# Routing prefix from two products of TensorE, with running sums on VectorE, placed behind the output product

### Which function is being tuned?

```python
uv = silu(xn @ uv_w.T)                      # u, v (256 each) and base (128)
kernel = square(relu((q @ k.T + w_rel[idx]) / sqrt_s))
x = x + x_norm * res_scale + (u * (kernel @ v)) @ o_w.T
probs = softmax(layernorm(x) @ Wr + br)     # 8 experts
scores, idx = top_k(probs, 2)
out = x + sum(scores * expert[idx](layernorm(x)))
```

### Which lines change?

VectorE keeps the running sums by tile: before_tile[t] holds, for each partition, the selections of all earlier batches and of the tiles before t. Three dependent additions of 128 x 8 fill tiles 1 to 3, behind the gating product; a fourth, in the positions, starts the next batch in the other half of the buffer. The reduction ssum and the sum selcum go. The prefix is then two products, and in the loop it is issued behind the output product.

```diff
             def prefix(b):
                 te.wait_ge(top_step, TOP * (b + 1))
                 nc.tensor.matmul(B_m[:, 0:T * NE], before_r[:, :], sel[:, :, :], start=True, stop=False)
-                for t in range(T - 1):
-                    nc.tensor.matmul(B_m[:, (t + 1) * NE:T * NE], ones_r[:, :],
-                                     sel[:, t, :].unsqueeze(1).broadcast_to([P, T - 1 - t, NE]),
-                                     start=False, stop=False, skip_group_check=True)
-                last = nc.tensor.matmul(B_m[:, 0:T * NE], ones_r[:, :], selcum[:, :].unsqueeze(1).broadcast_to([P, T, NE]),
-                                        start=False, stop=True)
-                last.then_inc(prefix_ps, 1)
+                nc.tensor.matmul(B_m[:, 0:T * NE], ones_r[:, :], before_tile[:, b % 2, :, :],
+                                 start=False, stop=True).then_inc(prefix_ps, 1)
...
-                if a < BATCH - 1:
-                    prefix(r)
-                else:
+                if a == BATCH - 1:
                     hidden(0)
                     hidden(1)
                 output(a)
+                if a < BATCH - 1:
+                    prefix(r)
             prefix(BATCH - 2)
...
+            def tiles_before(b, link):
+                for t in range(T - 1):
+                    link(tt(before_tile[:, b % 2, t + 1, :], before_tile[:, b % 2, t, :].bitcast(f32),
+                            sel[:, t, :].bitcast(f32), ALU.add))
...
             def positions(b, q):
...
-                link(red(ssum[:, :], sel[:, :, :].bitcast(f32).rearrange("p t e -> p e t"), AX, ALU.add))
...
-                link(tt(selcum[:, :], selcum[:, :].bitcast(f32), ssum[:, :], ALU.add), wait=False)
+                link(tt(before_tile[:, (b + 1) % 2, 0, :], before_tile[:, b % 2, T - 1, :].bitcast(f32),
+                        sel[:, T - 1, :].bitcast(f32), ALU.add), wait=False)
...
-                top(r)
+                tops = top(r)
                 gate(a, q)
+                tiles_before(r, tops)
...
                 if n == ROUTER_AT + 2:
-                    top(BATCH - 1)
+                    tiles_before(BATCH - 1, top(BATCH - 1))
```

More of the change, by code:

```diff
@@ L35 @@
 EPS = 1e-5
-POOL_A, POOL0, ROPE, SOFT, TOP, POS = 9, 22, 4, 10, 3, 6
+POOL_A, POOL0, ROPE, SOFT, TOP, POS = 9, 22, 4, 10, 6, 5
 SEG_AT = 13
@@ L176, in build_layer @@
         sel = sb("sel", [P, T, NE], f32r)
-        ssum = sb("ssum", [P, NE])
-        selcum = sb("selcum", [P, NE], f32r)
+        before_tile = sb("before_tile", [P, 2, T, NE], f32r)
         ones_r = sb("ones_r", [P, P], f32r)
@@ L894, in prefix @@
                 nc.tensor.matmul(B_m[:, 0:T * NE], before_r[:, :], sel[:, :, :], start=True, stop=False)
-                for t in range(T - 1):
-                    nc.tensor.matmul(B_m[:, (t + 1) * NE:T * NE], ones_r[:, :],
-                                     sel[:, t, :].unsqueeze(1).broadcast_to([P, T - 1 - t, NE]),
-                                     start=False, stop=False, skip_group_check=True)
-                last = nc.tensor.matmul(B_m[:, 0:T * NE], ones_r[:, :], selcum[:, :].unsqueeze(1).broadcast_to([P, T, NE]),
-                                        start=False, stop=True)
-                last.then_inc(prefix_ps, 1)
+                nc.tensor.matmul(B_m[:, 0:T * NE], ones_r[:, :], before_tile[:, b % 2, :, :],
+                                 start=False, stop=True).then_inc(prefix_ps, 1)
             def count(i, batches):
                 te.wait_ge(pos_step, POS * batches)
-                nc.tensor.matmul(B_m[:, 0:NE], ones_r[:, :], selcum[:, :], start=True, stop=True).then_inc(cnt_ps, 1)
+                nc.tensor.matmul(B_m[:, 0:NE], ones_r[:, :], before_tile[:, batches % 2, 0, :],
+                                 start=True, stop=True).then_inc(cnt_ps, 1)
             def block_rows(n):
@@ L1052, in scan_constants @@
                 cp(ident_r[:, :], ident[:, :])
-                ts(selcum[:, :], ones[:, 0:NE], 0.0, None, ALU.mult).then_inc(s_dve0, 1)
+                ts(before_tile[:, 0, 0, :], ones[:, 0:NE], 0.0, None, ALU.mult).then_inc(s_dve0, 1)
             def bias_row():
@@ L1213, in top @@
                         idf[:, :, :].unsqueeze(3).broadcast_to(ktne), ALU.is_equal))
-                link(tt(sel[:, :, :], pick[:, 0, :, :], pick[:, 1, :, :], ALU.add), wait=False)
+                link(tt(sel[:, :, :], pick[:, 0, :, :], pick[:, 1, :, :], ALU.add))
+                return link
+            def tiles_before(b, link):
+                for t in range(T - 1):
+                    link(tt(before_tile[:, b % 2, t + 1, :], before_tile[:, b % 2, t, :].bitcast(f32),
+                            sel[:, t, :].bitcast(f32), ALU.add))
             def positions(b, q):
```

### Where does the old version spend its time?

One profiled execution on the slowest core, in us unless ns is written; L12 is line 12 of the kernel. 1 busy time (PEld: TensorE's weight loads), 2 busy tenths in 40 slices (PEclk: granted clock), 3 DMA queues, 4 the chain that ended last, 5 costly groups with the idle time before them and its releaser, 6 DMA issues.

```text
span 358.3 us, 7708 instructions
## 1 busy us (share of the span) xinstructions
PE 322.3 (90%) x2041; PEld 258.7 (72%) x2041; DVE 240.6 (67%) x777; ACT 221.4 (62%) x441; POOL 189.8 (53%) x188
## 2 busy tenths in 40 slices
PE   5899999999999999989878299973999999999993
PEld 5646565757675757556378299963999999999993
DVE  4475869888889898997175157973335555478763
ACT  2649577686859585624324256752678888778750
POOL 4048342386868687663707734674555455455440
PEclk9699999999999999998989669997899999999998
DMA  7982300010111111110323131222232222483752
GB/s 188 269 264 73 113 2 29 0 63 30 59 32 53 37 44 47 42 46 2 103 55 85 52 82 52 71 76 67 69 90 76 76 77 70 136 235 107 226 136 90
DMA packets 39901, 30.69 MB, mean 86 GB/s; under 512 B 5636, under 2 KB 35888, under 8 KB 39860
## 3 DMA queue, kind: packets, MB, share of 16 engines
q1 hardware_dynamic: 34112, 21.09, 21.9%
q0 software_dynamic: 4192, 8.44, 6.9%
q10 hardware_dynamic: 1556, 0.66, 0.8%
HBM read 16.42 MB, written 11.87 MB: 79 GB/s over the span
## 4 chain that ended last, share of the span: by engine, by line
PE 60%; DVE 11%; issue 8%; POOL 8%; another core or an unknown queue 8%; ACT 2%; DMA 2%; DVEq 0%; ACTq 0%; POOLq 0%
PE B_o L932 17%; PE B_uv L921 15%; PE B_o L862 10%; POOL slots L505 5%; PE B_o L871 3%; PE B_S L844 2%; PE B_uv L834 2%; PE B_uv L826 2%; PE B_xT L818 2%; ACT s_rel L632 2%; DVE K L1349 2%; POOL rs L480 1%; PE B_m L887 1%; PE B_xT L812 1%
## 5 line engine op out<-in xcount | busy, mean ns | idle before, releaser
L544 POOL DMA_INDIRECT y<-u,xb x67 | 68.4, 1021 | 64.9 <-ACT u L678 38.4
L932 PE MATMUL B_o<-W2s,K 128*128 x568 | 79.2, 284 | 17.1 <-DVE K L1349 16.5
L932 PEld LDWEIGHTS B_o<-W2s,K 128*128 128x128 f32 x568 | 71.9, 198 | 20.1 <-issue 20.1
L505 POOL DMA_INDIRECT slots<-rows,pos x64 | 66.5, 1040 | 18.1 <-issue 18.1
L862 PE MATMUL B_o<-K,v 128*128 128x512 f32 x128 | 59.2, 595 | 0.0
L921 PE MATMUL B_uv<-xbT,t 128*128 128x128 f32 x288 | 38.6, 278 | 2.4 <-ACT xbT L673 2.4
L1349 DVE TENSOR_TENSOR K<-B_uv,t 128x512 f32<-128x512 f32 x36 | 24.7, 688 | 19.9 <-PE B_uv L921 10.4
L862 PEld LDWEIGHTS B_o<-K,v 128*128 128x128 f32 x128 | 23.0, 190 | 20.5 <-issue 19.8
L921 PEld LDWEIGHTS B_uv<-xbT,t 128*128 128x128 f32 x288 | 35.5, 194 | 3.1 <-issue 3.1
L844 PE MATMUL B_S<-qk 128*128 128x512 f32 x64 | 34.8, 626 | 2.1 <-DVE qk L1144 0.8
L667 ACT ACTIVATE t<-W1s 128x644 f32 x36 | 26.5, 738 | 15.9 <-DVE yd L1355 12.0
(11 more groups left out here) (232 smaller groups left out, 647.3 us busy)
## 6 DMA issues: line engine op xcount, KB each, us to landing
xb<-slots SPq DMA_DIRECT2D x71, 65.0 KB
x_all<-L_attn_x SPq DMA_DIRECT2D x8, 256.0 KB, 3.9
W1s<-L_ffn_W SPq DMA_DIRECT2D x1, 2048.0 KB, 9.0
rows<-rows SPq DMA_DIRECT2D x8, 256.0 KB
x_all<-y SPq DMA_DIRECT2D x4, 512.0 KB
out<-acc SPq DMA_DIRECT2D x7, 256.0 KB
y<-u,xb POOLq DMA_INDIRECT x67
slots<-rows,pos POOLq DMA_INDIRECT x64
```

The costliest lines, as they stand in the source:

```text
L505: pool.indirect_dma_start(out=slots, out_offset=bass.IndirectOffsetOnAxis(ap=pos[:, q % 2, c:c + 1], axis=0), in_=rows[:, q % 2, c // T, c ...
L544: pool.indirect_dma_start(out=y2, out_offset=bass.IndirectOffsetOnAxis(ap=xb[:, k, D:D + 1].bitcast(u32), axis=0), in_=yb[:, k, :], in_off ...
L932: last = nc.tensor.matmul(B_y[n % 2], hT[:, n % 2, c * P:(c + 1) * P], W2s[:, bass.ds(w + c * D, D)], start=(c == 0), stop=(c == T - 1))
```

### How fast was the old version?

| | |
|---|---|
| time, median of 3 runs | 357.1 us (355.99 to 358.54) |
| profiled execution: time, span | 360.06 us, 358.3 us |
| TensorE (PE) busy | 322.3 us, 90% |
| TensorE weight loads (PEld) busy | 258.7 us, 72% |
| VectorE (DVE) busy | 240.6 us, 67% |
| ScalarE (ACT) busy | 221.4 us, 62% |
| GpSimd (POOL) busy | 189.8 us, 53% |

### Faster or slower?

New time over old: 1.0123, so slower.

The changed kernel takes 361.24 us (median of 10 runs, 359.88 to 362.6) against 357.04 us for the kernel before (10 runs): 1.0123 times as long, 95% interval 1.0096 to 1.015. Ratios and intervals here are taken over the executions in the faster of the two states of a program, medians over all of them, so a ratio is not exactly the quotient of the two medians. The time lies 0.6 us above the range, and the move of 4.2 us is nearly four times the 1.1 us that were summed (0.9 us in the loop and 0.2 us behind it). The profiled execution took 365.15 us, longer than the median, as was that of the kernel before (360.06 us). From the page after: the span, the engines, and the busy tenths in 40 slices.

What follows compares the result with a forecast made beforehand. TensorE was taken as packed in the attention loop, VectorE in the iteration building the first block table. Loop +0.7 + 0.8 - 0.6 = +0.9 us, expert stage +0.2 us: 358.2 us, range 355.2 to 360.6.

Steps and rivals of the forecast that it cites:

- Each of four iterations gains 0.1 to 0.2 us, 0.6 us in all: Attention loop: with the prefix moved, the output product starts 0.3 us earlier; two products behind it take back some 0.2 us.
- The delays at the two count products cost +0.7 and +0.8 us: Late attention loop: positions wait for the output product; one count starts about 0.7 us later, then acc comes 0.8 us later still.
- The second step: End of the next iteration: positions, formerly within the 0.86 us before acc, run behind 0.3 us of prefix; acc 0.8 us later.
- The expert stage loses 0.2 us: Expert stage: 0.6 us of extra VectorE work twice, mostly in waits, and a few products fewer: +0.2 us.
- The way to the other side: Both delays vanish in waits for block loads and code, eight prefixes keep 0.28 us each: 355 us; no separate chance given.

### Why was the prediction wrong?

The main cause of the loss is the placement of the prefix behind the output product, and it acts in the attention loop: positions wait for the prefix, and what follows them on VectorE and GpSimd makes the gate (the product that the output product reads) late. With that move alone, made on the kernel before with five products and VectorE's old program, the kernel took 362.98 us against 357.26 us, 1.0188 times as long (interval 1.0115 to 1.0262); with the added work of VectorE alone it took 1.0061 times as long (1.0015 to 1.0106); with the whole change, 1.0123 times.

1. *Each of four iterations gains 0.1 to 0.2 us, 0.6 us in all.* This step failed, and its sign was wrong. The interval from the output product of iteration 1 to that of iteration 5 grew from 75.42 to 78.34 us, a loss of 2.92 us; 0.74 us had been gained ahead of it. In another traced execution of the kernel before that interval was 75.49 us, so the loss is far beyond the scatter. The forecast took the output product to start as soon as the gate was done and left the gate where it was. In the trace after, the gate itself is late: TensorE waits 0.58 to 0.91 us for it in each of iterations 2 to 5.

2. *Why the gate is late.* VectorE's positions wait for the prefix, some 0.7 us in each of iterations 2 to 5, and the residual sum behind them (acc) starts 3.55 us after the start of the output product in iteration 3, where it started 2.39 us after it. The forecast saw that positions would wait, but charged it only to iterations 5 and 6; in the others it put the delay at nothing and gave no reason. VectorE's idle time ahead of the logits, which could have taken it in, fell from 4.3 to 0.9 us between 64 and 145 us, so VectorE had little left.

3. *What was not seen at all.* A GpSimd chain starts at acc and reaches, 11.6 to 11.9 us later, a multiplication of 128 x 512 values (z, the normalised input of the next batch). Before, in iteration 4, more than half of this multiplication was over when VectorE subtracted the largest logit; after, nearly all of it lies upon that subtraction, which then ends with it. The subtraction took 2.05 us in iterations 2 to 5 before and 5.26 us after, 3.21 us more, and it stands ahead of the gate. With the subtraction moved 1.3 us later in the changed kernel, the interval fell from 78.34 to 76.14 us, which is 2.20 of the 2.92 us; the same move in the kernel before changed it only from 75.42 to 75.24 us. The kernel's time did not follow as far (360.66 us), so a gain in time isn't shown. The placement doesn't do this alone: with only the added work of VectorE the subtraction took 3.65 us in these iterations. The Trainium skill, page "SBUF — State Buffer", section "Who interferes with whom", says that a VectorE instruction with two SBUF inputs contends with a GpSimd instruction that reads SBUF. The trace agrees: the subtraction ends 0.07 us after the multiplication, in both kernels.

4. *The delays at the two count products cost +0.7 and +0.8 us.* The first came as forecast, if larger. That count product started 3.56 us behind the start of its output product in place of 2.58, and the interval around it, from iteration 5 to 6, grew by 1.11 us; with the added work alone it grew by 0.55 us, so not all of it is the placement. The second step failed: in iteration 6 acc was to come 0.8 us later still, but it started 3.12 us behind the start of the output product, where it had started 3.22 us behind it before. The idle 0.86 us ahead of acc, in which positions used to lie, had been made by the output product. It took 3.12 us before, as TensorE's granted clock fell within it from full speed (2.4 GHz) to half (1.2 GHz, from 162.0 us on), and 2.05 us at full speed after. So the faster product gave back what positions behind the prefix cost. The last interval grew by 0.53 us, from 22.71 to 23.24 us, but it was 23.56 us in the other execution of the kernel before, so no cost is shown there. With point 1 the two intervals make the 3.82 us by which the last output product came late (187.31 against 183.49 us); that they come to 1.64 us, near the 1.5 us of the forecast, is luck.

5. *The expert stage loses 0.2 us.* Not settled. From the last output product to the end took 176.1 us after and 174.8 us before, but 173.7 us in the other execution of the kernel before, so the traces don't size it. The kernel before with only that subtraction moved had the loop of the kernel before, yet took 360.55 us, while ten more runs of the kernel before itself, on another chip, took 357.77 us. So an edit that leaves the traced loop as it was can add some 3 us for a reason that no trace here shows, and what part of the 4.2 us has such a reason is open. Two products ahead of the output product, with the running sums, were not run, so the price of the placement inside the changed kernel isn't split off.

The way to the other side, a full 0.28 us kept in each of eight prefixes, did not happen: in five of the seven iterations TensorE had to wait for the gate, so the saved products were off the path.

### What carries over to other kernels?

A product that looks like pure load on the busiest engine may also be what another engine waits for: before it is moved behind a long product, count what its reader does next, and compare that with the reader's whole slack in the period, not with the wait nearest to it. Follow the delay into the third engine too: here it came out as a longer instruction, not as a wait. When a VectorE instruction of fixed size changes its length between two traces, as the subtraction did here, look for a GpSimd instruction that ends with it. And ask what made a wait before counting on it as slack: the 0.86 us ahead of acc had come from a product at half clock, and were gone in the changed kernel.

### What did the runs show of the hardware?

- One VectorE instruction, a subtraction of 128 x 40 with both inputs in SBUF, took between 0.19 and 1.56 us, by how much of a GpSimd multiplication (1.28 us, 128 x 512) was still to run. With the placement alone its record began at 119.76 us, 0.19 us ahead of the multiplication's at 119.95, and it still ended at 121.30, behind the multiplication's end at 121.23: an earlier start by the records did not let it end first. The profile books this as busy time, so VectorE's share rises and no wait appears.
- VectorE stands still for 6 to 7.5 us near 200 us, and for 5 to 6 us near 250 us, in all of these kernels (7.52 and 5.16 us in the kernel before). What holds it there isn't known from these runs. In the changed kernel's trace, VectorE also stood idle for 2.3 to 2.5 us at every fourth block from 264 to 313 us, which the traces of the other kernels lack; whether unprofiled runs have it can't be told.
- TensorE's granted clock fell from full speed (2.4 GHz) to half (1.2 GHz) within the output product of iteration 6 in the kernel before (3.12 us) and not in the changed kernel (2.05 us). TensorE had stood idle 0.40 us ahead of it before and 2.05 us after. With the statistics ahead of the positions it had stood idle 2.03 us and the clock still fell (2.76 us), so that idle time alone doesn't tell when it falls.
